# Eight-core transformer megakernel: ScalarE's function-table loads written by hand instead of placed by the compiler

## The chip, the cores and the metric

One Trainium2 chip, all 8 cores. The batch has 8 sequences and each core computes one of them from end to end; the cores exchange nothing. The metric is the device time of one launch in microseconds (us), which the slowest core sets. Each core has TensorE (PE, matrix products, with its weight loads shown as PEld), VectorE (DVE), ScalarE (ACT), GpSimd (POOL) and SyncE (SP, DMA issue). The engines run their own instruction streams in order and meet only at semaphores.

## The reference, cut to what matters

For x of shape (8, 512, 128), four residual blocks follow one another, each fed with a layer norm of x:

```
x = x + hyena(ln(x))          # projection, two rounds of long convolution by Fourier transform and gating
x = x + ffn2(ln(x))           # 2 layers: l2-normed, rotary, windowed attention (8 heads of 64, window 64), then
                              #   layer norm, h @ w1 + b1 -> a * gelu(g), @ w2 + b2
x = x + attention(ln(x))      # one head of 128; softmax over tril(Q K^T)/sqrt(128)
x = x + experts(ln(x))        # softmax gate, top 2 of 8, relu(x @ W1 + b1) @ W2 + b2
```

Three kinds of nonlinear function come from ScalarE's function tables: Exp (the softmax of the windowed attention, the softmax of the one-head attention, the gate), Gelu (the hidden layer of ffn2, exact form) and the plain ones (Square, Identity, Relu, copies). Exp lies in one table set, `exp_and_others`, and Gelu in another, `gelu_and_others`; the plain ones lie in both.

## The kernel before, in words

Tokens lie in 4 tiles of 128, or in 2 pairs of tiles. The work is cut into units, each a stage with a key: `("ex", (l, t, par))` is the exponentials of layer l, tile t and the even or odd heads. `PROGRAM` holds one order of units per engine, written out by hand, and each engine's block walks its own order and waits for semaphores that the others raise. Nothing else sets the order. The digits behind TensorE's units name the banks of its accumulator memory (PSUM, `ps`).

ScalarE's block walks the list "scalar" of `PROGRAM`. Its units that need a certain table set are these:

- `ex`: the exponentials of the windowed attention (line 889), one unit for 4 heads of one tile, 4 instructions. It waits for `pt_ps` (the buffer is free) and for `nmax` (VectorE has the negated row maximum, lines 1155 and 987).
- `w1`: Gelu on one third of the hidden layer of one pair (line 925). It waits for `w1_ps` (TensorE's product, line 497) and for `glu` (the buffer is free).
- `sc`: the exponentials of the one-head attention (lines 942 and 945). It waits for `nmax1`.
- `gate`: one small exponential (line 951). It waits for `gate_d`.

In that order the Exp and Gelu units come as: Exp for layer 0's tiles, Gelu (0,0), Gelu (0,1), Exp for layer 1, Gelu (1,0), Exp of `sc`, Gelu (1,1), Exp of the gate and everything after it. Before the change the source says nothing of tables; the compiler puts a load, shown as `ACT_TABLE_LOAD`, ahead of an instruction whose function the current set lacks. That gives 7 loads: one at the start and 6 switches.

How a wait is laid out matters here. When a unit asks for two semaphores, the wait asked for first rides on the unit's first instruction, and the other becomes a waiting instruction of its own ahead of it. The compiler's load goes directly ahead of the first instruction. So in `ex` the order before the change is: wait for `nmax`, load, first exponential (with the wait for `pt_ps`). In `w1` it is: wait for `glu`, load, first Gelu (with the wait for `w1_ps`). In `sc`, `gate` and the first `w1` there is a single wait, and it rides on the instruction behind the load.

Near the one switch from Gelu back to Exp inside the attention, the neighbours are these. On ScalarE: `sq` (Square of the product, line 853), then `ex` (1,0,0), then `xT` (1,1) (two casts, lines 839 and 840), `pt` (copy, line 899), `ex` (1,0,1). On TensorE: the transposes of `xT` (1,1) (line 606), `pt` (1,0,0) (line 657, waits for the exponentials), then `qkv` products (lines 487, 488 and 490), with `warm` units (line 517, matrix products of zeros into an unused bank) among them. On VectorE: `mx` (lines 1155 and 987, tile `nm`), `ssq` (line 1119), `xT`'s low half (line 987, tile `hT_lo`, waits for the two casts), then `rope` and `ssq` units back to back.

Of the kernel before, what the change touches and what calls it, by code (L numbers as in the profile page):

```python
# [313 lines left out]
def build(nc, packs, x_dram, pack_dram, out):  # L314
# [4 lines left out]
    with ctx:  # L319
# [116 lines left out]
        def of_pair(p):  # L436
            return slice(TP * p, TP * (p + 1))
# [358 lines left out]
        def _(act):  # L796
# [3 lines left out]
            def need(name):  # L800

                if name not in seen:
                    seen.add(name)
                    act.wait_ge(loaded[name], LOADED)

            act.dma_start(x[:, of_pair(1), :], x_rows[:, of_pair(1), :]).then_inc(x_in[1], 16)
            for name in BESIDE:
                act.dma_start(pack_sb[name], pack_dram[name]).then_inc(loaded[name], 16)

            for stage, key in program_of("scalar"):  # L810
                if stage == "split":

# [33 lines left out]
                elif stage == "sq":  # L846
                    l, t, n = key
                    act.wait_ge(sem["qkv_ps"], n_of("qkv_ps", key))
                    earlier = before("sq", key, 2)
                    if earlier:  # L850

                        act.wait_ge(sem["ss"], n_of("ss", earlier, 1))
                    activation(sq[:, n * HEADS:(n + 1) * HEADS, :].rearrange("p h d -> p (h d)"),  # L853
                               bank("qkv", key, "o"), ACT.Square).then_inc(sem["sq_sb"], 1)
                elif stage == "vc":
                    l, t = key
                    act.wait_ge(sem["qkv_ps"], n_of("qkv_ps", (l, t, 2)))
                    if l:

                        act.wait_ge(sem["av_ps"], n_of("av_ps", (l - 1, min(t + 1, T - 1))))  # L860
                    copy(vv[:, t, :, 0:DH], bank("qkv", (l, t, 2), "o").rearrange("p (h d) -> p h d", h=HEADS)).then_inc(
                        sem["v_sb"], 1)
                elif stage == "qkt":
                    l, t, n = key
                    act.wait_ge(sem["qkt_ps"], n_of("qkt_ps", key))
                    o = bank(stage, key, "T").rearrange("p (j q) -> p j q", q=P)
                    if n:
                        if l:

                            act.wait_ge(sem["sim_ps"], n_of("sim_ps", (l - 1, min(t + 1, T - 1))))  # L870
                        copy(kT[:, :, k_at(t):k_at(t) + P], o).then_inc(sem["qkT_sb"], 1)  # L871
                    else:
                        earlier = before("sim", (l, t), 2)
                        if earlier:

                            act.wait_ge(sem["sim_ps"], n_of("sim_ps", earlier))
                        copy(qT[ring("sim", (l, t))][:, :, :], o).then_inc(sem["qkT_sb"], 1)  # L877
                elif stage == "ex":
                    l, t, par = key
                    g = ring("sim", (l, t))  # L880
                    earlier = before("sim", (l, t), 2)
                    if earlier:

                        act.wait_ge(sem["pt_ps"], n_of("pt_ps", (*earlier, par)))
                    act.wait_ge(sem["nmax"], n_of("nmax", key))
                    o = bank("sim", (l, t), par)
                    for j in range(HEADS // 2):
                        h = 2 * j + par
                        last = activation(pr[g][:, par, j, :], o[:, j * FRAME:(j + 1) * FRAME], ACT.Exp,  # L889
                                          bias=nm[:, g, par, j:j + 1], scale=ss[:, ring("sim", (l, t), 4), 2, h:h + 1])  # L890
                    last.then_inc(sem["exp"], 1)
                elif stage == "pt":
                    l, t, par = key
                    earlier = before("sim", (l, t), 2)
                    if earlier:

                        act.wait_ge(sem["av_ps"], n_of("av_ps", earlier))
                    act.wait_ge(sem["pt_ps"], n_of("pt_ps", key))
                    copy(pT[ring("sim", (l, t))][:, par, :, :].rearrange("p j q -> p (j q)"),  # L899
                         bank(stage, key, "T")).then_inc(sem["pt_sb"], 1)  # L900
                elif stage == "ot":
                    act.wait_ge(sem["ot_ps"], n_of("ot_ps", key))
                    earlier = before(stage, key, 2)
                    if earlier:

                        act.wait_ge(sem["wo_ps"], n_of("wo_ps", earlier))
                    copy(oT[ring(stage, key)][:, :, :].rearrange("p j q -> p (j q)"),
                         bank(stage, key, "T")).then_inc(sem["oT_sb"], 1)
                elif stage == "fT":
                    l, p = key  # L910
                    need(f"ffn{l}")
                    act.wait_ge(sem["fT_ps"], n_of("fT_ps", key))
                    o = bank(stage, key, "T")[:, 0:CP]
                    for dst in (hn_parts[0][:, p, :], o):
                        activation(dst, o, ACT.Identity, bias=w[f"ln_b{l}"],
                                   scale=w[f"ln_g{l}"]).then_inc(sem["hn"], 1)
                elif stage == "w1":
                    l, p, j = key
                    n = HJ[j][1]
                    act.wait_ge(sem["w1_ps"], n_of("w1_ps", key, 2))  # L920
                    earlier = before("w1", key, 2)
                    if earlier:

                        act.wait_ge(sem["glu"], n_of("glu", earlier))
                    activation(gel[ring(stage, key)][0:n, :], bank(stage, key, "ag")[0:n, CP:2 * CP], ACT.Gelu,
                               bias=w[f"b1{l}"][0:n, 1, j:j + 1]).then_inc(sem["gelu"], 1)
                elif stage == "zT":
                    j, p = key
                    act.wait_ge(sem["zT_ps"], n_of("zT_ps", key))
                    copy(zT[j][0][:, cols(p)], bank(stage, key, "T")[:, 0:CP]).then_inc(sem["zT_sb"], 1)  # L930
                elif stage == "l1p":
                    p = key[0]
                    need("l1")
                    act.wait_ge(sem["l1p_ps"], n_of("l1p_ps", key, 2))
                    for n, dst in enumerate((l1q[:, p, :], l1k[:, cols(p)])):
                        activation(dst, bank(stage, key, "QK")[:, n * CP:(n + 1) * CP], ACT.Identity,
                                   bias=w["l1_bqk"][:, n:n + 1]).then_inc(sem["l1qk_sb"], 1)
                elif stage == "sc":
                    p = key[0]
                    act.wait_ge(sem["nmax1"], n_of("nmax1", key))  # L940

                    activation(l1m[p][:, 3, :], l1m[p][:, 1, :], ACT.Exp)
                    for n, t in enumerate(tiles(p)):
                        o = bank(stage, key, n)[:, 0:(t + 1) * P]
                        last = activation(o, o, ACT.Exp, bias=l1m[p][:, 1, n:n + 1], scale=L1_SCALE,
                                          accum_out=l1m[p][:, 2, n:n + 1])
                    last.then_inc(sem["exp1"], 1)
                elif stage == "gate":
                    p = key[0]
                    act.wait_ge(sem["gate_d"], n_of("gate_d", key))  # L950
                    activation(gm[p][:, 5, :], gm[p][:, 4, :], ACT.Exp).then_inc(sem["gate_exp"], 1)
                elif stage == "gT":
                    act.wait_ge(sem["gT_ps"], n_of("gT_ps", key))
                    copy(scT[:, cols(key[0])], bank(stage, key, "T")[0:E, 0:CP]).then_inc(sem["gT_sb"], 1)
                elif stage == "exA":
                    p, e = key
                    need("experts")
                    act.wait_ge(sem["exh_ps"], n_of("exh_ps", key))
                    earlier = before("exA", key, 4)
                    if earlier:  # L960

                        act.wait_ge(sem["exy_ps"], n_of("exy_ps", earlier))
                    for c in range(EH // P):
                        activation(eh[ring("exA", key, 4)][:, c, :], bank(stage, key, "h")[:, c * CP:(c + 1) * CP],  # L964
                                   ACT.Relu, bias=w["e_b1"][:, e, c:c + 1]).then_inc(sem["relu"], 1)
# [434 lines left out]
```

## Time and profile before

| | |
|---|---|
| median of 3 runs | 192.36 us (190.43, 192.36, 193.41) |
| profiled execution, own time | 190.62 us |
| profiled execution, span of the slowest core (core 3) | 187.5 us; all cores 186.1 to 187.5 us |
| busy time in the span | PE 165.5 (88%), PEld 142.4 (76%), DVE 139.2 (74%), ACT 107.5 (57%), POOL 67.5 (36%) |
| chain of work that ended last | PE 41%, DVE 39%, issue 6%, DMA 5%, ACT 5%, POOL 2% |

The profiled execution's own time is its span and 3.1 us around it. A core's span runs from its first to its last instruction. The chain of work follows the last instruction back to what released it, step by step. PE's busy share says little by itself, since matrix products are pipelined and the `warm` units count as busy.

### The profile page before, as it was taken

How to read it: one execution, taken by the hardware profiler on the slowest of the kernel's cores; microseconds unless marked ns; L12 is line 12 of the kernel's file. 1: busy time of each engine (PE TensorE's matmuls, PEld its weight loads, DVE VectorE, ACT ScalarE, POOL GpSimd, SP SyncE). 2: the span in 40 equal slices, each digit the busy share in tenths (PEclk: the TensorE clock that was granted, in tenths of full speed). 3: DMA queues.
4: the chain of work that ended last, by engine and by line, in shares of the span. 5: the costliest groups of instructions: out<-in, count | busy, mean ns of one | idle time of the engine just before them, and what ended most of it. 6: DMA issues, size and time to landing. Idle time of an engine off the chain costs nothing.

```text
span 187.5 us, 4271 instructions; the slowest of 8 cores (186.1 to 187.5 us)
## 1 busy us (share of the span) xinstructions
PE 165.5 (88%) x1524; PEld 142.4 (76%) x1524; DVE 139.2 (74%) x456; ACT 107.5 (57%) x243; POOL 67.5 (36%) x66
## 2 busy tenths in 40 slices
PE   6999767999889795998996998797999799999995
PEld 6788666777566673896984877576988599799995
DVE  4724657799999988349998899967567955978363
ACT  2122540565799586847449859499337836845450
POOL 0200981269785529503438348332012110010000
PEclk9999996999999999999998899999999999999999
DMA  5999996034001000000200050100000000000100
GB/s 102 278 323 335 325 344 212 4 75 99 2 3 28 0 3 2 3 0 0 62 0 0 3 115 3 30 0 3 0 3 0 0 0 5 0 0 0 33 0 28
DMA packets 3814, 11.38 MB, mean 61 GB/s; under 512 B 465, under 2 KB 1746, under 8 KB 3410
## 3 DMA queue, kind: packets, MB, share of 16 engines
q1 hardware_dynamic: 3376, 10.79, 19.4%
q10 hardware_dynamic: 418, 0.33, 0.7%
q8 instruction: 12, 0.20, 0.4%
q14 instruction: 8, 0.07, 0.1%
HBM read 8.99 MB, written 0.26 MB: 49 GB/s over the span
## 4 chain that ended last, share of the span: by engine, by line
PE 41%; DVE 39%; issue 6%; DMA 5%; ACT 5%; POOL 2%; SPq 1%; DVEq 0%; ACTq 0%; POOLq 0%
PE ps L791 8%; DVE ps L987 6%; DVE t L987 6%; DMA pack_dft<-in_dft 5%; DVE peak L1155 4%; DVE ss L1119 4%; PE ps L497 3%; PE ps L686 3%; DVE pack_dft L987 3%; PE ps L494 3%; PE ps L495 3%; PE ps L723 2%; DVE arena L987 2%; DVE pack_filters L987 2%; DVE pack_attn L1203 2%
## 5 line engine op out<-in xcount | busy, mean ns | idle before, releaser
L1372 POOL TENSOR_TENSOR ss<-ss,neg_half 128x8 f32<-128x8 f32 x16 | 26.1, 1640 | 21.2 <-DVE ss L1121 21.1
L517 PE MATMUL ps<-still 128*128 128x256 f32 x136 | 23.5, 323 | 1.5 <-DVE qT L980 1.5
L889 ACT ACTIVATE spectra<-ps,nm,ss 128x128 f32<-128x128 f32 x64 | 23.4, 475 | 0.8 <-DVE nm L987 0.8
L517 PEld LDWEIGHTS ps<-still 128*128 128x128 f32 x136 | 20.6, 222 | 2.1 <-DVE qT L980 1.5
L1341 POOL TENSOR_TENSOR rs<-rs,neg_half 128x2 f32<-128x2 f32 x8 | 5.7, 715 | 36.3 <-DVE rs L987 36.2
L964 ACT ACTIVATE pack_experts<-ps,pack_experts 128x256 f32<-128x256 f32 x32 | 12.7, 475 | 9.8 <-PE ps L497 8.2
L791 PE MATMUL ps<-pack_experts 128*128 128x128 f32 x128 | 16.0, 277 | 0.0
L791 PEld LDWEIGHTS ps<-pack_experts 128*128 128x128 f32 x128 | 15.0, 192 | 0.1
L657 PE MATMUL ps<-pack_permute,spectra 128*128 128x128 f32 x64 | 10.2, 284 | 3.0 <-ACT spectra L889 2.9
L853 ACT ACTIVATE sq<-ps 128x512 f32<-128x512 f32 x16 | 9.8, 610 | 3.8 <-PE ps L490 3.6
L1119 DVE TENSOR_REDUCE ss<-sq 128x8 f32<-128x512 f32 x16 | 10.9, 680 | 1.2 <-ACT sq L853 1.1
L487 PE MATMUL ps<-wqkv_hi,hT_hi 128*128 128x512 f32 x24 | 11.2, 468 | 0.4 <-ACT hT_hi L840 0.4
L1310 DVE SCALAR_TENSOR_TENSOR x<-ps,lg,x 128x128 f32<-128x128 f32 x32 | 9.7, 346 | 2.3 <-PE ps L791 2.1
L1155 DVE TENSOR_REDUCE peak<-ps 128x4 f32<-128x512 f32 x16 | 11.0, 685 | 0.0
L657 PEld LDWEIGHTS ps<-pack_permute,spectra 128*128 128x128 f32 x64 | 7.2, 143 | 4.9 <-ACT spectra L889 4.5
L490 PE MATMUL ps<-wqkv_hi,hT_lo 128*128 128x512 f32 x24 | 10.3, 428 | 0.6 <-DVE hT_lo L987 0.4
L899 ACT COPY pT<-ps 128x512 f32<-128x512 f32 x16 | 9.5, 623 | 1.3 <-PE ps L657 1.3
L488 PE MATMUL ps<-wqkv_lo,hT_hi 128*128 128x512 f32 x24 | 9.9, 415 | 0.0
L671 PE MATMUL ps<-vskew,pT 128*64 128x65 f32 x128 | 9.1, 224 | 0.8 <-issue 0.7
L871 ACT COPY arena<-ps 128x512 f32<-128x512 f32 x8 | 4.8, 599 | 8.8 <-PE ps L625 8.8
L671 PEld LDWEIGHTS ps<-vskew,pT 128*64 128x64 f32 x128 | 8.1, 138 | 2.3 <-issue 2.1
L647 PEld LDWEIGHTS ps<-arena,qT 64*64 64x64 f32 x256 | 7.0, 133 | 3.6 <-ACT qT L877 2.1
(217 smaller groups left out, 468.9 us busy)
## 6 DMA issues: line engine op xcount, KB each, us to landing
pack_experts<-in_experts SPq DMA_DIRECT2D x1, 2120.0 KB, 27.1
vskew<-arena SPq DMA_DIRECT2D x14, 130.0 KB, 2.3
pack_attn<-in_attn SPq DMA_DIRECT2D x1, 1280.0 KB, 15.2
pack_ffn<-in_ffn SPq DMA_DIRECT2D x2, 601.0 KB, 18.4
pack_attn<-in_attn SPq DMA_DIRECT2D x1, 1152.0 KB, 18.7
pack_filters<-in_filters SPq DMA_DIRECT2D x1, 768.0 KB, 7.6
pack_dft<-in_dft SPq DMA_DIRECT2D x1, 704.0 KB, 9.8
pack_rope<-in_rope SPq DMA_DIRECT2D x1, 640.0 KB, 11.3
```

The source lines that it names most:

```text
L487: mm(o, acts[0], weights[0], start=True, stop=False)
L490: return mm(o, acts[1], weights[0], start=False, stop=True)
L517: last = mm(o[:, 0:CP], still[:, 0:P], still[:, 0:CP], start=True, stop=True)
L657: last = tr(o[:, j * P:(j + 1) * P], src[:, par, j, :], ident)
L671: last = mm(o[q, j * (DH + 1):(j + 1) * (DH + 1)], weights[:, par, j, q], values[:, t, 2 * j + par, :], start=True, stop=True)
L791: last = mm(o[:, n * D:(n + 1) * D], eh[ring("exA", key, 4)][:, c, n * P:(n + 1) * P], w["e_w2"][:, e, c, :], start=c == 0, stop=c == EH / ...
L889: last = activation(pr[g][:, par, j, :], o[:, j * FRAME:(j + 1) * FRAME], ACT.Exp, bias=nm[:, g, par, j:j + 1], scale=ss[:, ring("sim", (l ...
L964: activation(eh[ring("exA", key, 4)][:, c, :], bank(stage, key, "h")[:, c * CP:(c + 1) * CP], ACT.Relu, bias=w["e_b1"][:, e, c:c + 1]).the ...
L987: return v.tensor_tensor(o, i0, i1, op)
L1119: v.reduce_sum(ss[:, g4, 0, of_heads], sq[:, of_heads, :], AX).then_inc(sem["ss"], 1)
L1155: v.tensor_reduce(peak[:, g, par, :], bank("sim", (l, t), par).rearrange("p (j k) -> p j k", k=FRAME), AX, ALU.max, negate=True).then_inc( ...
L1372: g_.tensor_tensor(ss[:, g4, 2, of_heads], ss[:, g4, 1, of_heads], neg_half[:, 0:HEADS], ALU.pow).then_inc(sem["rnorm"], 1)
```

## The change

A helper `load_set` writes the table load into ScalarE's stream, once for each change of set, and the units `ex`, `w1`, `sc` and `gate` call it ahead of their waits. One call stands at the start, behind ScalarE's three DMA issues. A load written by hand switches the compiler's own placing off, so these are all the loads there are. The order of units on every engine, all semaphores, buffers and all other instructions are the same.

```diff
+            loaded_set = []
+
+            def load_set(name):
+
+                if loaded_set[-1:] != [name]:
+                    loaded_set.append(name)
+                    nc.scalar.preload_act_table_set(name)
+
             act.dma_start(x[:, of_pair(1), :], x_rows[:, of_pair(1), :]).then_inc(x_in[1], 16)
...
+            load_set("exp_and_others")
             for stage, key in program_of("scalar"):
...
                     earlier = before("sim", (l, t), 2)
+                    load_set("exp_and_others")
                     if earlier:
 
                         act.wait_ge(sem["pt_ps"], n_of("pt_ps", (*earlier, par)))
                     act.wait_ge(sem["nmax"], n_of("nmax", key))
...
                     n = HJ[j][1]
+                    load_set("gelu_and_others")
                     act.wait_ge(sem["w1_ps"], n_of("w1_ps", key, 2))
...
                 elif stage == "sc":
                     p = key[0]
+                    load_set("exp_and_others")
                     act.wait_ge(sem["nmax1"], n_of("nmax1", key))
...
                 elif stage == "gate":
                     p = key[0]
+                    load_set("exp_and_others")
                     act.wait_ge(sem["gate_d"], n_of("gate_d", key))
```

## Rows read from the trace of the kernel before

**Rows 1.** Cores: span and mean granted TensorE clock of each core.

```profile
core 1: 186.8 us, clock 1.000
core 3: 187.5 us, clock 0.982
core 4: 187.5 us, clock 0.982
```

**Rows 2.** Groups by line, ScalarE: count, busy us, mean ns, idle before the group.

```profile
L889 ACT ACT_TABLE_LOAD x1 | 1.3, 1283 | 2.2 <-DVE nm L987 2.2
```

**Rows 3.** Timeline, ScalarE, core 3, first two loads: start us, us, work, [idle before].

```profile
2.42 1.28 ACT L819 ACT_TABLE_LOAD   x1 [2.42 <-issue]
...
77.02 0.59 ACT L899 COPY pT<-ps 128x512 f32<-128x512 f32 x1 [0.55 <-PE ps L657]
77.63 1.28 ACT L925 ACT_TABLE_LOAD   x1
```

**Rows 4.** Timeline, ScalarE, core 3, 95 to 102 us.

```profile
95.30 0.60 ACT L853 ACTIVATE sq<-ps 128x512 f32<-128x512 f32 x1 [0.48 <-PE ps L490]
98.09 1.28 ACT L889 ACT_TABLE_LOAD   x1 [2.19 <-DVE nm L987]
99.38 1.51 ACT L889 ACTIVATE spectra<-ps,nm,ss 128x128 f32<-128x128 f32 x4
100.77 0.36 ACT L839 CAST hT_hi<-ps 64x256 fp32r<-64x256 f32 x1
101.14 0.37 ACT L840 CAST hT_hi<-ps 64x255 fp32r<-64x255 f32 x1
```

**Rows 5.** Timeline, VectorE, core 3, the same stretch.

```profile
97.84 0.16 DVE L987 TENSOR_TENSOR nm<-peak,ss 128x4 f32<-128x4 f32 x1
...
100.58 0.16 DVE L987 TENSOR_TENSOR nm<-peak,ss 128x4 f32<-128x4 f32 x1
101.54 0.86 DVE L987 TENSOR_TENSOR hT_lo<-ps,hT_hi 64x256 fp32r<-64x256 f32 x2 [0.80 <-ACT hT_hi L840]
...
105.13 0.69 DVE L1119 TENSOR_REDUCE ss<-sq 128x8 f32<-128x512 f32 x1 [0.48 <-ACT sq L853]
```

**Rows 6.** Timeline, TensorE, core 3, the same stretch.

```profile
99.20 0.44 PE L606 MATMUL ps<-pack_permute,y 128*128 128x128 f32 x2 [0.43 <-DVE y L987]
100.95 0.88 PE L657 MATMUL ps<-pack_permute,spectra 128*128 128x128 f32 x4 [1.31 <-ACT spectra L889]
```

**Rows 7.** Timeline, ScalarE, core 3, the four later loads.

```profile
130.34 1.28 ACT L925 ACT_TABLE_LOAD   x1
...
141.54 1.28 ACT L942 ACT_TABLE_LOAD   x1
143.59 0.20 ACT L942 ACTIVATE l1m<-l1m 128x2 f32<-128x2 f32 x1 [0.77 <-DVE l1m L1239]
...
146.05 1.28 ACT L925 ACT_TABLE_LOAD   x1
147.54 0.48 ACT L925 ACTIVATE pack_ffn<-ps,pack_ffn 128x256 f32<-128x256 f32 x1 [0.20 <-PE ps L497]
...
157.60 1.28 ACT L951 ACT_TABLE_LOAD   x1
```

**Rows 8.** Busy time from 101 to 105 us: core 1, core 3, core 4.

```profile
core 1: us, PE busy (x) PEld busy (x) DVE busy (x) ACT busy (x) POOL busy (x), PEclk, DMA share, GB/s
101.00:105.00 4.00, 3.91 (x20) 3.01 (x21) 3.27 (x7) 3.81 (x10) 2.21 (x2) 1.00 0.00 0
...
101.00:105.00 4.00, 4.00 (x13) 3.27 (x14) 2.99 (x6) 3.08 (x8) 2.14 (x2) 0.57 0.00 0
...
101.00:105.00 4.00, 3.27 (x18) 2.49 (x19) 3.06 (x8) 3.81 (x11) 2.89 (x3) 1.00 0.00 0
```

**Rows 9.** Chain of work that ended last, core 3: start us, us, what.

```profile
98.09 1.28 ACT L889
...
130.34 0.91 ACT L925
```

## The prediction

> **What bounds the kernel now.** I read the spans of the cores first. They lie within 1.4 us of each other, three cores share the longest, 187.5, and a core that kept its full clock ends at 186.8 [rows 1]. So what counts is a gain on every core, not on one. The chain of waits puts 41% on TensorE, 39% on VectorE and 5% on ScalarE (table above). ScalarE is busy 57% of the span, so a shorter ScalarE stretch is worth something only where another engine stands still for it. I then looked for the table loads, in the groups by line [rows 2], and for what stands before and behind each in ScalarE's timeline [rows 3, 4, 7]. Last I read the timelines of VectorE and TensorE around the one load that moves [rows 5, 6].
>
> **The change, load by load.** It removes no load and adds none. The order of Exp and Gelu units calls for one set at the start and six switches before as after, and each costs 1.28 us [rows 3, 4, 7]. What can change is when a load starts. Written ahead of its unit's waits, it starts when the previous instruction ends, so it gains what ScalarE idled before the load, and at most the load's own length.
>
> - The first load stands at 2.42, behind the three DMA issues [rows 3]. Its place is the same. Nothing.
> - The Gelu load at 77.63 starts 0.02 us after the copy ends (77.02 + 0.59 = 77.61) [rows 3]. There is no idle time to use. Nothing.
> - The four later loads are at 130.34, 141.54, 146.05 and 157.60 [rows 7]. At 141.54 the wait for VectorE comes behind the load (0.77 us idle, then the exponential), and at 146.05 the wait for TensorE does (0.20 us). These loads are ahead of their decisive waits already. I read the timeline around the other two as well: each load starts within 0.02 us of the end of its predecessor. At 130.34 and 146.05 a wait for `glu` does stand ahead of the load, but that buffer came free long before. Nothing, four times.
> - The Exp load at 98.09 is the exception. Square ends at 95.90 (95.30 + 0.60), then ScalarE idles 2.19 us for `nmax`, and the load begins only when that has come [rows 2, 4]. The view names `nm` as what ended the idle time, and `nm` ends at 98.00 (97.84 + 0.16) [rows 5]. After the change the load runs from 95.90 to 97.19, which is 0.8 us before `nm` is there. It is hidden whole, and the exponentials start near 98.11 instead of 99.38.
>
> So one load of seven leaves ScalarE's path, 1.28 us, and it does lie on the chain that ended last [rows 9]. The cover that hides it is the 2.19 us in which ScalarE waits for VectorE. Were it shorter than 1.28, the remainder would come back.
>
> **How much of the 1.28 us reaches the end.** Two engines stood still for these exponentials.
>
> VectorE stood 0.80 us at 100.74 (100.58 + 0.16) until the two casts of `xT` were done, then took `hT_lo` at 101.54 [rows 5]. The casts follow the exponentials in ScalarE's queue. With the load gone they could start at 99.49, but they also need TensorE's transposes, which end at 99.64 (99.20 + 0.44) [rows 6]. So they run from about 99.66 for 0.36 and 0.37 us [rows 4], and end near 100.40. VectorE is busy with `nm` until 100.74 and goes on without a break: its gain is the gap, 0.80 us less a few hundredths of hand-over, 0.78. It cannot be more, since all that VectorE does between 97.84 and 100.74 hangs on nothing that moved. What is late next is VectorE itself.
>
> TensorE stood 1.31 us until its transposes of the exponentials at 100.95 [rows 6]. It starts them near 99.68 and gains 1.27.
>
> Behind this point I see no gap of VectorE before 122 on core 1 other than this one. On core 3 there is a second, 0.48 us before `ssq` at 105.13 [rows 5]. From there both cores run the same work at the same distance up to the end. So the smaller of the two gains passes on, VectorE's: **0.78 us**. TensorE's extra half microsecond turns into idle time before its next transposes of keys, which wait for VectorE and GpSimd.
>
> **The second gap and the clock.** In the 4 us from 101 core 3 was granted 0.57 of the clock, so TensorE was at the 1.2 GHz level for most of it, after doing almost nothing between 99.64 and 100.95. It issued 13 products where core 1, at 2.4 GHz, issued 20 [rows 6, 8]. That made Square late and opened the 0.48 us gap. Core 1 had the same idle time and kept its clock, and so did core 4 [rows 8], so the drop is not certain even now. The change closes the idle time before it to almost nothing (99.64 to 99.68). I expect no drop here any more. With the drop or without it, core 3 gains VectorE's second gap too, because Square is 1.27 us earlier: 0.80 + 0.48 = 1.28 us. Core 4 has no drop here and the same span of 187.5. It gains 0.78 alone and then sets the end. **Sum: 187.5 - 0.78 = 186.7 us for the slowest core.**
>
> **The Trainium skill, weighed.** The rows show a switch of 1.28 us, with its predecessor ending 0.02 us before and the exponential starting 0.01 us behind it (98.09 + 1.28 = 99.37, then 99.38) [rows 3, 4]. The Trainium skill, "ScalarE: Activation LUTs", section What ACT_TABLE_LOAD costs, gives 1283 ns for the load, where the trace agrees, and about 1380 ns of drain besides, 2.66 us for every switch; no drain of that size shows in these rows. An estimate by that page: hoisted to 95.90 the switch would last until 98.56, the casts would end at 100.69 (98.56 + 1.39 + 0.74), and the sum would still be 0.78, but with 0.05 us to spare in place of 0.34. The same page, section What happens when an exp ACTIVATE runs, says that the compiler places a load right before the ACTIVATE that needs it. What speaks against the change is how this trace bears that out: right before the instruction is already ahead of the wait that rides on it, in five of six switches.
>
> **Rivals.**
> - *More.* The slowest core of the next execution is one like core 3, with both gaps, or VectorE finds slack I don't see: 1.28 us. For it: three of eight cores had a drop here. Against: core 4. Own time 189.3.
> - *All switches gain.* If every load stood behind its waits, as the plain reading of the skill's rule has it, the change would also take the 0.91 us at 130.34 off the chain [rows 9]: 0.78 + 0.91 = 1.7 us, own time 188.9. Against it: 0.77 and 0.20 us of idle time behind two loads, none before [rows 7].
> - *Nothing.* The change does not do what it says where it would count. Another wait at `ex` or `xT`, hidden until now, holds the casts until 101.5. Against it: VectorE's wait names the casts, and their other input is there at 99.64. Own time 190.6.
> - *Slower.* TensorE's idle time is not removed but moved, to stretches between 107 and 112 where it now waits for VectorE by up to 0.5 us more, and the clock drops somewhere behind that, in the experts, where TensorE's products are on the chain. The price is that of core 3's stretch at full exposure: 43% of 4 us, 1.7 us [rows 8]. It decides from the point where it costs more than the 0.78 gained. Net 0.9 us slower, own time 191.5. Against it: I saw the granted clock stay full from 107 on in all cores, though VectorE sets TensorE's pace there today.
>
> **How the numbers follow.** The profiled execution took 190.62 us, which lies 1.74 below the median of the three runs, 192.36, and near the fastest, 190.43. Of the four executions shown the middle is (190.62 + 192.36) / 2 = 191.49. The forecast is 0.78 less: 190.7 us (against the profiled execution's own time, 189.8). Chances: forecast 0.55; more 0.17; all switches 0.04; nothing 0.13; slower 0.11. The range runs from the fastest execution less the larger gain, 190.43 - 1.28 = 189.15, rounded down to 189.0, to the slowest execution with nothing gained, 193.4. That covers every case but the ends of the last two and the switch rival, under 2 in 10. By 2%, which is about what a measurement of this kernel can tell from no change, everything here is the same: 2% is 3.8 us, more than twice any gain or loss worked out. Faster 0.02, same 0.95, slower 0.03.
>
> **What would show it.** In the changed kernel's ScalarE timeline: a load within 0.05 us of Square's end, near 95.9, and the first exponential within 0.05 us of `nm`'s end, with no load between them. In VectorE's: no gap before `hT_lo`, which starts near 100.8. In TensorE's: transposes (line 657) near 99.7 and full clock from 101 to 105 on all cores. The loads near 77.6, 130, 141, 146 and 157 still start at once behind their predecessors. Everything from 106 on comes about 0.8 us earlier on a core like core 1. I would be wrong if a gap of about 0.8 us opened again between 102 and 120 on VectorE, if the load still started with `nm`, or if the stretch behind 160 grew.

## The result, and the profile after

The changed kernel took 190.65 us (median of 21 executions, 189.31 to 191.71). The kernel before, on the same chip in the same session, took 191.38 us (21 executions, 190.35 to 194.21). The quotient of these two medians is 0.9962; the ratio on record is 0.9954, with a 95% interval of 0.9933 to 0.9974. That is a small gain of 0.5 to 1.3 us, well inside the 2% that counts as no difference. The forecast was 190.7 us and a gain of 0.78 us. Some executions of these kernels fall into a slower state, in which the cores of one die are granted a lower clock, and the times and ratios given for the experiments leave them out.

The cores' spans in the profiled execution (own time 190.32 us) look like no gain at all. The columns are span and mean granted TensorE clock.

```profile
core 1: 187.9 us, clock 0.982
core 3: 185.8 us, clock 1.000
core 4: 186.8 us, clock 0.982
```

The slowest core is 0.4 us longer than before [rows 1]. To see the change, one has to take the early part out, which it does not touch. I take as a mark the start of `nm` for unit `ex` (1,0,0), the last VectorE instruction ahead of the load that moves, and measure from there to the end of the span. (Line numbers are 9 to 13 higher in the changed kernel; its loads stand at line 812, in the helper.) Here is that instruction on core 1 of the changed kernel, in VectorE's timeline (start us, us, work):

```profile
99.92 0.17 DVE L1000 TENSOR_TENSOR nm<-peak,ss 128x4 f32<-128x4 f32 x1
```

From it to the end are 187.9 - 99.92 = 88.0 us. Core 3 below has the mark at 97.73 and the same distance, 88.0. All eight cores of the changed kernel have 88.0, within 0.05. In the kernel before, five cores have 88.9, as core 1 with 186.8 - 97.92 = 88.9:

```profile
97.92 0.16 DVE L987 TENSOR_TENSOR nm<-peak,ss 128x4 f32<-128x4 f32 x1
```

The three cores whose clock dropped near 101 us have 89.6 to 89.7, as core 3 with 187.5 - 97.84 = 89.66 [rows 5]. So behind the mark the change gains 0.9 us on an undisturbed core and 1.5 to 1.6 us on one that had the drop. Ahead of the mark a core took 97.2 to 98.6 us in the kernel before, and 97.5 to 100.8 us in the two profiled executions of the changed kernel. Core 1 lost its time there.

ScalarE's timeline, core 3 of the changed kernel, answers to [rows 4] (start us, us, work, and in brackets the idle time before):

```profile
95.18 0.60 ACT L862 ACTIVATE sq<-ps 128x512 f32<-128x512 f32 x1 [0.47 <-PE ps L490]
95.80 1.28 ACT L812 ACT_TABLE_LOAD   x1
97.99 1.50 ACT L899 ACTIVATE spectra<-ps,nm,ss 128x128 f32<-128x128 f32 x4 [0.91 <-DVE nm L1000]
99.56 0.37 ACT L848 CAST hT_hi<-ps 64x256 fp32r<-64x256 f32 x1
99.94 0.37 ACT L849 CAST hT_hi<-ps 64x255 fp32r<-64x255 f32 x1
```

The load starts 0.02 us behind Square and ends 0.91 us before the exponentials start. The wait for `nm` stands between them, and the exponentials follow the end of `nm` by 0.09 us. VectorE, the same core, answers to [rows 5]:

```profile
97.73 0.17 DVE L1000 TENSOR_TENSOR nm<-peak,ss 128x4 f32<-128x4 f32 x1
...
100.47 0.16 DVE L1000 TENSOR_TENSOR nm<-peak,ss 128x4 f32<-128x4 f32 x1
100.55 0.85 DVE L1000 TENSOR_TENSOR hT_lo<-ps,hT_hi 64x256 fp32r<-64x256 f32 x2
...
103.56 0.67 DVE L1132 TENSOR_REDUCE ss<-sq 128x8 f32<-128x512 f32 x1
```

Both gaps are gone, the 0.80 before `hT_lo` and the 0.48 before `ssq`. TensorE answers to [rows 6]:

```profile
99.09 0.44 PE L606 MATMUL ps<-pack_permute,y 128*128 128x128 f32 x2 [0.44 <-DVE y L1000]
99.55 0.66 PE L657 MATMUL ps<-pack_permute,spectra 128*128 128x128 f32 x4
```

Its 1.31 us of idle time is gone too. The six other loads of the order still stand at once behind their predecessors. Four of them, on ScalarE of core 3, answer to [rows 7]:

```profile
128.65 1.28 ACT L812 ACT_TABLE_LOAD   x1
...
139.83 1.28 ACT L812 ACT_TABLE_LOAD   x1
141.88 0.20 ACT L954 ACTIVATE l1m<-l1m 128x2 f32<-128x2 f32 x1 [0.77 <-DVE l1m L1252]
144.34 1.28 ACT L812 ACT_TABLE_LOAD   x1
...
155.87 1.28 ACT L812 ACT_TABLE_LOAD   x1
```

The wait of 0.77 us behind the load at 139.83 is still there to the hundredth. From the last `nm` of the windowed attention to the end of the span both kernels take 60.3 to 60.4 us, 60.36 in the middle. The whole gain therefore lies between the mark and that point: 28.54 us before on an undisturbed core, 27.65 us after.

The chain of work that ended last gives ScalarE 3% in place of 5%, though it is the chain of another core than before, core 1.

### The profile page after: what moved, and what is told of

Read it like the earlier page. It is cut to its first block, busy times and chain, and to the rows that moved or that the text cites. A ratio compares the mean times of both kernels' runs of the same rounds, so it can differ in the third digit from the quotient of the medians.

```text
span 187.5 us, 4271 instructions; the slowest of 8 cores (185.5 to 187.9 us)
## 1 busy us (share of the span) xinstructions
PE 165.0 (88%) x1524; PEld 142.0 (76%) x1524; DVE 139.0 (74%) x456; ACT 107.5 (57%) x243; POOL 67.5 (36%) x66
## 4 chain that ended last, share of the span: by engine, by line
PE 43%; DVE 41%; issue 7%; ACT 3%; POOL 2%; DMA 2%; DVEq 0%; ACTq 0%; POOLq 0%
PE ps L791 8%; DVE ps L1000 7%; DVE t L1000 6%; DVE ss L1132 5%; DVE peak L1168 4%; PE ps L497 3%; PE ps L686 3%; DVE pack_dft L1000 3%; PE ps L494 3%; PE ps L495 3%; PE ps L723 2%; DVE arena L1000 2%; DMA x<-in_x 2%; PE ps L517 2%; DVE pack_filters L1000 2%
## 5 line engine op out<-in xcount | busy, mean ns | idle before, releaser
L812 ACT ACT_TABLE_LOAD x7 | 9.0, 1283 | 2.5 <-issue 2.4
```

## The experiments

**My theory** was that one load of seven left the path and that VectorE's gap alone decided how much of it arrived. **The rivals** were that other switches gain as well, that TensorE or the clock sets the amount, and that a switch costs more than its 1.28 us (the drain). Ten kernels ran, the last of them the changed kernel once more. Distances are from the mark to the end of the span unless told otherwise, and each is read from one profiled execution with its eight cores.

### Undo the one load that moved

```diff
                     earlier = before("sim", (l, t), 2)
-                    load_set("exp_and_others")
                     if earlier:
                         act.wait_ge(sem["pt_ps"], n_of("pt_ps", (*earlier, par)))
                     act.wait_ge(sem["nmax"], n_of("nmax", key))
+                    load_set("exp_and_others")
```

> All tables by hand and ahead of the waits as in the changed kernel, but the Exp load of ex (1,0,0) alone goes behind its two waits. My theory: this is the kernel before. Exponentials start 1.54 us after nm, VectorE has its 0.8 us gap before hT_lo again, nm to the end is 88.9 us, and 89.6 on the cores where the clock drops near 101, which comes back on some. Ratio to before 1.000 within 0.002. Rival, that writing the loads by hand or moving the others is what helped: 88.0 to 88.4 us, ratio 0.996.

Measured: 190.7 us (median of eight executions) beside 190.7 for the kernel before, ratio 1.0034 (0.9978 to 1.009), an interval wider than the 0.002 that I had named. The distance is back at 88.9 on five cores and at 89.1 to 89.2 on two. One core, 4, has 89.6 and this row in the window of 101 to 105 us (us, PE, PEld, DVE, ACT and POOL busy, granted clock, DMA share, GB/s):

```profile
101.00:105.00 4.00, 4.00 (x15) 3.14 (x14) 3.27 (x7) 2.88 (x7) 1.93 (x2) 0.57 0.02 4
```

On the two cores with 89.1 to 89.2 the excess lies behind the last `nm`. So the place of this one load holds the whole effect, and with it undone the clock drop can occur again. That the loads are written by hand does nothing by itself.

### Undo the others too much

```diff
@@ w1, sc and gate, each
-                    load_set(...)
                     act.wait_ge(...)
+                    load_set(...)
```

> All tables by hand: the Exp load of the attention stays ahead of its waits as in the changed kernel, the five other switches go behind all waits of their unit. Measured from VectorE's nm of ex (1,0,0) to the end of the core's span: 88.9 in the kernel before (89.6 on cores with the clock drop at 101), 88.0 in the changed one. My theory: the five loads gained nothing because the compiler had put them ahead of the wait that decides. Then putting them behind costs about 0.9 us at Gelu (1,0), 1.3 at the one-head exponentials, 1.3 at Gelu (1,1), 0.1 at the gate and 0 at Gelu (0,0): 90.5 to 91.6 us from nm to the end, and 1.5 to 2.7 us slower than the kernel before. Rival, that the place of these loads doesn't matter since they are covered by other engines anyway: 88.0 us and 0.9 us faster than before.

Measured: two executions of 194.75 and 196.78 us, beside 190.7 for the kernel before. That is 4 to 6 us slower, more than the 1.5 to 2.7 us that I had expected. ScalarE, core 3:

```profile
129.88 1.28 ACT L812 ACT_TABLE_LOAD   x1 [0.92 <-PE ps L497]
143.10 1.28 ACT L812 ACT_TABLE_LOAD   x1 [2.06 <-DVE l1m L1252]
147.88 1.28 ACT L812 ACT_TABLE_LOAD   x1 [1.59 <-PE ps L497]
161.30 1.28 ACT L812 ACT_TABLE_LOAD   x1 [0.79 <-DVE gm L1000]
```

Now each load has its wait in front of it. Core 0, which had no drop behind the mark, takes 91.67, and 91.67 - 88.0 = 3.65 us. How the loads share this can be read from how late each unit comes after the mark, against core 0 of the changed kernel. The first Gelu of (1,0) is 0.88 late. The one-head exponentials are 2.17 late, but VectorE's step behind them (RECIPROCAL of `l1m`) only 1.72, so 0.45 us of slack took up part of that load. Behind Gelu (1,1) it is 2.9, and behind the gate 3.66. This is the first VectorE instruction that waits for the gate's exponential, first core 0 of the changed kernel, then core 0 here:

```profile
157.28 0.17 DVE L1299 TENSOR_SCALAR gm<-gm 128x2 f32<-128x2 f32 x1 [0.78 <-ACT gm L964]
...
161.19 0.17 DVE L1299 TENSOR_SCALAR gm<-gm 128x2 f32<-128x2 f32 x1 [1.55 <-ACT gm L964]
```

So the four loads cost 0.9, 0.8, 1.2 and 0.8 us. I had put 1.3 on the second and 0.1 on the gate, and the two errors nearly cancelled in the sum. These positions matter, then, and the compiler's placing already had them right. My forecast ruled out the rival of "all switches gain" for that reason.

Seven of the eight cores take 93.0 to 93.2 instead of 91.67, which I had not expected. The window of 148 to 155 us, first core 0, then core 3 (columns as above):

```profile
148.00:155.00 7.00, 5.19 (x43) 4.71 (x43) 3.56 (x14) 3.98 (x9) 1.10 (x2) 1.00 0.00 0
...
148.00:155.00 7.00, 6.22 (x29) 5.46 (x28) 2.88 (x9) 2.84 (x5) 0.82 (x1) 0.51 0.00 0
```

Core 3 issued 29 products where core 0 issued 43, at a granted clock of 0.51, the 1.2 GHz level nearly throughout. Ahead of this stretch TensorE stands still for longer than in the changed kernel, on core 3 for 0.92 us before a product at 145.91 where it was 0.18. Seven cores then had a drop, at 1.3 to 1.5 us each. Core 0 stood still as long (0.93 us) and kept its clock, so that the idle time is the cause is argued from the order of events. This is my "slower" rival as a mechanism: a drop there does occur, and I priced it at 1.7. None of the 16 profiled cores of the changed kernel had it, and its idle times there are as before.

### Lengthen the hidden load: two, then three

```diff
                     load_set("exp_and_others")   # before it, at ("ex", (1, 0, 0)) alone:
+                    if (l, t, par) == (1, 0, 0):
+                        for other in ('natural_log_exp_and_others',):                    # two loads
+                        for other in ('natural_log_exp_and_others', 'gelu_and_others'):  # three loads
+                            load_set(other)
```

> The changed kernel with two loads in place of one ahead of ex (1,0,0) (another set, then Exp's): 2.57 us where ScalarE has 2.2 us to wait. My theory (VectorE's gap decides, TensorE has slack): exponentials 0.65 us after nm in place of 0.26, TensorE's transposes 0.4 later, hT_lo still about 2.82 after nm because the casts end just in time, nm to the end 88.0 to 88.1 us. Rival, that TensorE's earlier start is what counted: 88.4 us.

> Three loads ahead of ex (1,0,0), 3.85 us. My theory: exponentials 1.94 us after nm, which is 0.40 later than in the kernel before; hT_lo 4.1 after nm; nm to the end 89.3 us on cores without the clock drop, 89.9 to 90.0 with it, and the drop appears again since TensorE is idle for 1.7 us. Rival, that something other than the exponentials' start sets hT_lo: under 89.

Two loads: 88.0 to 88.2, as with one. ScalarE and VectorE of core 0:

```profile
95.87 0.60 ACT L862 ACTIVATE sq<-ps 128x512 f32<-128x512 f32 x1 [0.48 <-PE ps L490]
96.49 2.57 ACT L812 ACT_TABLE_LOAD   x2
99.07 1.50 ACT L902 ACTIVATE spectra<-ps,nm,ss 128x128 f32<-128x128 f32 x4
...
98.41 0.16 DVE L1003 TENSOR_TENSOR nm<-peak,ss 128x4 f32<-128x4 f32 x1
...
101.23 0.85 DVE L1003 TENSOR_TENSOR hT_lo<-ps,hT_hi 64x256 fp32r<-64x256 f32 x2
```

The exponentials start 0.5 us after `nm` ended, TensorE's transposes are 0.4 us later than in the changed kernel, and nothing is lost: `hT_lo` still follows with no gap. So what TensorE gained beyond VectorE's part is worth nothing here. VectorE sets the amount.

Three loads: 89.3 on four of the undisturbed cores (89.4 and 89.6 on two more, with the excess behind the last `nm`), worse than the kernel before. Core 0:

```profile
96.22 3.86 ACT L812 ACT_TABLE_LOAD   x3
...
102.25 0.85 DVE L1003 TENSOR_TENSOR hT_lo<-ps,hT_hi 64x256 fp32r<-64x256 f32 x2 [1.19 <-ACT hT_hi L849]
```

The gap is 1.19 where the kernel before had 0.80, and the end is 89.3 - 88.9 = 0.4 later than there. The difference of gaps arrives one for one. Two cores (2 and 6) had a clock drop between 101 and 106 us again and took 90.1.

These two also settle the drain. The loads took 2.57 us for two and 3.86 for three, 1.29 each, with the neighbours 0.01 to 0.02 us away. The Trainium skill, "ScalarE: Activation LUTs", section What ACT_TABLE_LOAD costs, has about 1380 ns of drain on top of 1283 ns for every switch to a different set. Here the 1283 ns agree and no drain shows, in single or in consecutive switches. The two-load kernel has nearly the stretch of 2.66 us that I had worked out by that page of the Trainium skill, and the gain was the same as with one load, as I had worked out too.

### Fill TensorE's idle time, leave the load alone

The kernel before, with two more `warm` units between `xT` (1,1) and `pt` (1,0,0):

```diff
-WARM, WARM_EACH = 34, 4
+WARM, WARM_EACH = 36, 4
-         ... sim.15 w2.6 warm.0 xT.4 pt.7
+         ... sim.15 w2.6 warm.0 xT.4 warm.0 warm.0 pt.7
```

> The kernel before (the compiler's loads) with two more warm units on TensorE between the transposes of xT (1,1) and those of pt (1,0,0), 0.9 us of the 1.3 us in which it stood still. Seven of the 24 core spans with the Exp load behind its wait (before, Exp alone behind, three loads) had the clock drop near 101; none of the 16 with it hidden did. My theory: the drop comes from that idle time, its 0.66 us is a cost of its own, and the 0.8 us gap of VectorE is another. Then here no core drops near 101, VectorE's gap before hT_lo stays, and nm of ex (1,0,0) to the end is 88.9 us on all eight cores. Rival, that the drop comes from something else in the stretch: one or more of eight cores near 101 again, 89.6 us.

The seven in that text is a miscount: up to there, six of 24 core spans in kernels with the exponentials that late had a drop near 101 us (three in the kernel before, one with the load put back, two with three loads). Measured: TensorE and VectorE, core 0:

```profile
100.21 0.71 PE L517 MATMUL ps<-still 128*128 128x256 f32 x4
100.88 0.66 PE L657 MATMUL ps<-pack_permute,spectra 128*128 128x128 f32 x4
...
101.48 0.86 DVE L987 TENSOR_TENSOR hT_lo<-ps,hT_hi 64x256 fp32r<-64x256 f32 x2 [0.79 <-ACT hT_hi L840]
```

The gap of 0.79 stays and the distance is 88.9 on six cores, 89.05 on two. No core drops near 101. So the 0.9 us belong to the load: they stay lost when the idle time is filled. That the 0.7 us of a dropped core belong to TensorE's idle time fits too, but one look at eight cores does not exclude chance, since six in 24 would leave eight cores alone once in ten times. Two things speak for it beside this. With three loads, written by hand and ahead of the wait, TensorE stood still for 1.7 us and two of eight cores dropped; with two it was 0.4 us and none did. And over all profiled kernels with the load hidden or the idle time filled it is none of 72 cores.

### Where VectorE's path can be shortened

The square sums of one tile over one head of eight, which leaves out the norms of the other seven:

```diff
+                    some = slice(n * HEADS, n * HEADS + 1) if key == (1, 1, 1) else of_heads
-                    v.reduce_sum(ss[:, g4, 0, of_heads], sq[:, of_heads, :], AX).then_inc(sem["ss"], 1)
+                    v.reduce_sum(ss[:, g4, 0, some], sq[:, some, :], AX).then_inc(sem["ss"], 1)
```

> The changed kernel with one of VectorE's row sums, ssq (1,1,1), taken over one head in place of eight (the norms of seven heads of one tile are left stale), which takes about 0.6 us off VectorE some 6 us behind the load. My theory: VectorE is what the stretch from 97 to 120 is bound by, and TensorE has 0.4 us to spare: first to last nm of layer 1 falls from 27.65 by 0.4 to 0.6 us. Rival, that VectorE's lost gap is only followed by another limit (ScalarE or TensorE) at the same place: less than 0.2 us.

```profile
97.69 0.17 DVE L1000 TENSOR_TENSOR nm<-peak,ss 128x4 f32<-128x4 f32 x1
97.77 0.22 DVE L1133 TENSOR_REDUCE ss<-sq 128x1 f32<-128x64 f32 x1
...
100.11 0.16 DVE L1000 TENSOR_TENSOR nm<-peak,ss 128x4 f32<-128x4 f32 x1
100.19 0.85 DVE L1000 TENSOR_TENSOR hT_lo<-ps,hT_hi 64x256 fp32r<-64x256 f32 x2
```

VectorE, core 3: the instruction took 0.22 instead of 0.68 us. It stands right behind the mark and 2 us behind the start of the load, not 6 as that text has it. Of the 0.46 saved, 0.14 was lost again ahead of the next `y` instruction, which takes TensorE's product, and the stretch from the mark to the last `nm` fell from 27.65 to 27.33. The rest, 0.32, reached the end. The change left VectorE as the bound of this stretch. The size was below the 0.4 to 0.6 us that I had expected, since the instruction itself gave only 0.46 and part of it went into that wait.

### Load still earlier

```diff
+                    if key == (0, 1, 2):          # right behind the last Gelu of the pair
+                        load_set("exp_and_others")
```

> The changed kernel with the Exp load as early as it can stand: right behind the last Gelu of (0,1), ahead of the copy of qT and of Square. Theory: a load placed where ScalarE doesn't wait is paid. The copy of qT comes 1.3 us later, the scores too, nm of ex (1,0,0) is 5.1 to 5.3 us behind that Gelu in place of 3.98, and from the Gelu to the end it is 92.4 to 93.2 us in place of 92.0, so most or all of the gain is lost. Rival, that any place ahead of the wait is as good: 92.0 us.

```profile
95.52 0.48 ACT L936 ACTIVATE pack_ffn<-ps,pack_ffn 85x256 f32<-85x256 f32 x1
96.02 1.28 ACT L812 ACT_TABLE_LOAD   x1
97.31 0.59 ACT L886 COPY qT<-ps 128x512 f32<-128x512 f32 x1
...
100.23 1.16 ACT L899 ACTIVATE spectra<-ps,nm,ss 128x128 f32<-128x128 f32 x3 [1.83 <-DVE nm L1002]
```

ScalarE, core 0. The load now delays the copy of `qT`, which TensorE's scores need (TensorE waits 0.67 us for it), and VectorE's row maximum waits 0.40 us for the scores. The mark comes 4.46 us after the start of that Gelu, in place of 3.98. From the Gelu to the end it is 92.5, where the changed kernel has 92.0 and the kernel before 92.9. About half the gain is gone. I had expected the mark to come later still, at 5.1 to 5.3. Here the load belongs into the last idle time ahead of its unit, not simply early.

### Gelu ahead of a copy

In ScalarE's order `pt w1` became `w1 pt` at the switch near 129 us, the one that my rival of all switches had in view.

```diff
-         ... pt pt pt ex fT pt w1 w1 w1 ot ot zT l1p sc
+         ... pt pt pt ex fT w1 pt w1 w1 ot ot zT l1p sc
```

> The changed kernel with one more swap in ScalarE's order: w1 (1,0,0) with its Gelu load ahead of the last pt copy of layer 1. TensorE's product for it is there 0.39 us before the load ends now (129.55 against 129.93 on a core where the kernel before has it at 130.3). Expected: first Gelu of (1,0) 4.2 us after the last nm in place of 4.57, the copy 1.9 us later, which av has room for; last nm to the end 60.0 us in place of 60.36. Rival, that the late copy holds av, the normalisations and the product behind: 60.6 to 61.5 us. Ratio to before 0.994 by theory, 0.997 to 1.002 by the rival.

```profile
127.81 1.28 ACT L812 ACT_TABLE_LOAD   x1
129.22 0.48 ACT L936 ACTIVATE pack_ffn<-ps,pack_ffn 128x256 f32<-128x256 f32 x1
129.60 0.58 ACT L909 COPY pT<-ps 128x512 f32<-128x512 f32 x1
130.06 1.05 ACT L936 ACTIVATE pack_ffn<-ps,pack_ffn 128x256 f32<-128x256 f32 x2
```

189.64 us (median of five executions) beside 190.49 for the kernel before, ratio 0.9951 (0.9882 to 1.0019). The first Gelu comes 0.4 us sooner after the last `nm` (4.18 in place of 4.57), but the next one now waits behind the copy, and the end comes 0.0 to 0.1 us sooner (60.22 to 60.38, in place of 60.36, where I had expected 60.0). On the chain of waits that load showed 0.91 us [rows 9]; little of that was to be had by order.

### Fill the early idle time, and the change again

With the load gone from the path, what still separates the cores is the stretch near 30 us. I added five `warm` units there, beside the order of the last experiment.

```diff
-         cvB.34 warm.7 warm.0 hyO.1 warm.2 warm.3 warm.7 xT.0 ...
+         cvB.34 warm.7 warm.0 warm.0 warm.0 warm.0 hyO.1 warm.2 warm.3 warm.7 warm.7 warm.7 xT.0 ...
-WARM, WARM_EACH = 34, 4
+WARM, WARM_EACH = 39, 4
```

> The changed kernel with the swap of Gelu and copy (0.1 us by the trace) and five more warm units where TensorE stands still early on: three before hyO (1.9 us idle now), two before xT (1.0 to 1.4 us idle). In the profiled executions so far 31 of 56 cores had the clock at its lower level somewhere from 24 to 38 us, which makes nm of ex (1,0,0) come anywhere from 97.2 to 100.8. My theory: those drops come from this idle time as the one near 101 did; with it filled hardly any core drops there, nm comes at 97.2 to 98.2 on all, the slowest core's span is 186.2 or less, ratio to before 0.988 to 0.992. Rival, that they come from idle time elsewhere or from the loads of data in flight then: half the cores still drop, ratio 0.994 to 0.997 as for the changed kernel.

> The changed kernel itself beside the last one, on the same chip and against the same runs of before. Expected ratio 0.9954 within 0.003, nm of ex (1,0,0) to the end 88.0 us on every core, no clock drop near 101.

The "31 of 56" in the first text is a miscount as well. It was 44 of 80 then, and with the second run of the change it is 47 of 88 profiled cores without this fill that had an early drop (the kernel before 5 of 8, the change 5 of 8 and 3 of 8). Here TensorE's timeline in the changed kernel, core 0, at the two places:

```profile
28.84 0.68 PE L596 MATMUL ps<-arena,pack_permute 128*128 128x128 f32 x4 [1.89 <-DVE arena L1000]
...
32.33 0.44 PE L606 MATMUL ps<-pack_permute,y 128*128 128x128 f32 x2 [1.38 <-DVE y L1028]
```

and with the fill, core 3:

```profile
28.45 0.71 PE L517 MATMUL ps<-still 128*128 128x256 f32 x4
29.00 0.60 PE L596 MATMUL ps<-arena,pack_permute 128*128 128x128 f32 x4
```

The windows of 29 to 40 us, first core 1 of the changed kernel, then core 5 with the fill:

```profile
29.00:40.00 11.00, 9.36 (x44) 8.20 (x45) 7.35 (x30) 3.07 (x7) 2.94 (x3) 0.69 0.23 81
```

```profile
29.00:40.00 11.00, 10.39 (x66) 8.82 (x66) 8.11 (x32) 4.53 (x11) 3.03 (x3) 1.00 0.24 83
```

With the fill all eight cores kept the full clock throughout. The mark lies at 97.6 to 98.5 us and the slowest core is core 5 with 186.4 us, both a little above what I had expected (98.2 and 186.2). The time is 189.0 us (ten executions), ratio 0.9917 (0.9874 to 0.9959). The changed kernel, run again in the same way, took 189.7 us (twelve executions), ratio 0.996 (0.9924 to 0.9996), which repeats the first result. Its distance was 88.0 on four cores and 88.1 to 88.2 on the other four, where I had expected 88.0 on all, and no core dropped near 101.

The intervals of the two overlap, so that the filled version beats the change by its times alone is not shown. What is shown is the clock: in the timed executions 76 of 80 core spans had it whole with the fill, 54 of 96 in the change, 92 of 176 in the kernel before. The mean over the executions of the slowest core's span was 187.35 us with the fill, 187.55 in the change and 188.33 before.

So full clock on nearly every core bought little at the end, and there are two reasons. The fill has a price. Among the cores with the full clock throughout, the median span was 186.1 us with the fill and 185.6 in the second run of the change, and the mean of all cores' spans was 186.27 with it and 186.06 without. And an execution still ends with one late core: the mean of the slowest is 1.1 us above the mean of all (187.35 and 186.27). In three of the ten executions that was a core that still had a drop (187.7 to 188.6 us), in two others a core at full clock (187.3 and 189.1). The filled version beats the kernel before, and its median is the lowest of those with more than two executions. Since the swap of `w1` and `pt` gave about 0.1 us in its own run, what there is of a difference should be the fill's. That is argued, not measured apart.

## Why the prediction was right, point by point

- **Which load moves.** Right. One load of seven, from 0.09 us behind `nm` to 0.02 us behind Square, hidden whole. The exponentials follow `nm` by 0.09 us, where I had said within 0.05. The six others stand where they stood, and pushing four of them back behind their waits cost 3.65 us and, on seven cores, a clock drop besides, which shows that the placing before had them ahead already.
- **Who decides the amount.** Right: VectorE. With two loads TensorE gave up 0.4 us and the end did not move. With three, VectorE's gap was 0.4 longer than in the kernel before and the end as much later. A shorter VectorE instruction moved the end of the stretch.
- **The size of VectorE's term: too small.** The term was "the gap, 0.80 us less a few hundredths of hand-over, 0.78", and it measured 0.89. The sign of the hand-over was wrong. I took `hT_lo` to follow the end of `nm`, 0.16 us after its start. In the rows above it starts 0.08 us after `nm` has started (100.47, then 100.55). With nothing left to wait for, it starts while `nm` still runs, so the true loss was 0.80 plus that 0.08 that the gap's count leaves out. Taken from the mark, `hT_lo` starts after 3.70 us before and 2.82 after, 0.88 less, and VectorE keeps that distance up to the end.
- **The second gap.** Right that it goes with the first. On core 3 I summed 0.80 + 0.48 = 1.28, and it was 89.66 - 88.04 = 1.6. So the visible gap of 0.48 is not all that a drop costs: against core 1, core 3 was 0.57 late at the `ssq` behind that gap, by the same uncounted 0.08, and 0.67 late from its `mx` at 110.28 on. The sentence that both cores run the same work at the same distance from the second gap on was therefore not quite right.
- **The clock near 101 us.** Right: no drop in any core of any kernel with the load hidden. The test with `warm` units and the load left alone, and the one with three loads, point to the idle time and not to the load's place as what it hangs on.
- **The slowest core's span.** The forecast of 186.7 was 187.9. The distance behind the mark was shorter than I had summed; core 1's mark lay at 99.92, after an early drop. I had read the spread of spans as given and not asked where in the span it arises. The median was near the forecast because the base, 191.49, was near 191.38 and the gain near the 0.73 between the medians. That they agree within 0.05 us is in part luck: the base came from four executions, and by the ratio the gain is 0.9. Given the interval of 0.5 to 1.3 us, the times alone could not have told 0.78 from 0.89. The mark could.
- **The rivals.** "Nothing" and "all switches" fell on the traces. "More" is what the cores with the drop gained, 1.5 to 1.6 us where it had 1.28, but it took such a core for the slowest, and core 1, which ended last, was none. "Slower" didn't come about, though the kernel with four loads behind their waits showed its price, 1.3 to 1.5 us where I had 1.7.
- **The rule of the Trainium skill.** By my estimate its drain would have left the sum unchanged, and the two loads that stand in for it did leave the distance at 88.0. The drain itself does not show here. Where the compiler places a load stands in the Trainium skill, "ScalarE: Activation LUTs", section Step-by-step: what each stage is for ("right before this ACTIVATE"), one section below the one that I named, and the traces agree: the load at 98.09 is followed 0.01 us behind its end by the exponential [rows 4], and the waits of 0.77 and 0.20 us stand behind their loads [rows 7].

One thing stays open. Of cores with the same idle time some drop and some don't (core 1 and core 3 before [rows 8]), and no trace here tells them apart. Also, a recorded full clock does not say that TensorE ran at it from the start. In the second run of the change core 7 came to 188.8 us with 1.000 recorded throughout, and its VectorE was 3.3 us late already at 16 us. The trace shows what it waited for: TensorE's products between 7 and 14 us took nearly twice as long as on the other cores. The same eight products of zeros, first core 6, then core 7:

```profile
7.23 1.20 PE L517 MATMUL ps<-still 128*128 128x256 f32 x8
```

```profile
8.00 2.06 PE L517 MATMUL ps<-still 128*128 128x256 f32 x8
```

From 9 to 12 us core 6 issued 25 products and core 7 issued 13. The latest core of the kernel with four loads behind their waits, whose mark came at 100.76, shows the same 13. So some of what looks like spread at full clock is TensorE at half its pace near the start, which the `warm` units added here don't reach.

## What to carry to other kernels

Look for a table load behind an idle time, not for table loads: the bracket on the load's own row says whether it stands behind its wait. Only such a load gains, at most the smaller of its length and that idle time, and what arrives is the gap it leaves on the engine that is the bound. Try the last idle time ahead of its unit first, neither behind the wait nor in front of work that others need. When cores differ more than the change gains, measure from the last instruction ahead of it.

## What the hardware showed that I had not expected

- The granted clock falls behind idle stretches of TensorE that look harmless, on some cores and not on others, and the price depends on the place: 0.7 us near 101 us (six of 24 cores, behind 1.3 to 1.7 us of idle time), 1.3 to 1.5 us between 148 and 158 us (seven of eight cores, with four loads behind their waits). Near 30 us a drop goes with marks up to 2.3 us later than on cores of the same execution without one (99.92 and 97.6), or costs nothing: in the second run of the change two cores with a drop had their marks at 97.47 and 97.63, where the earliest without one was at 97.50.
- With products of zeros in the idle stretches no profiled core dropped in those places. In the timed executions 4 of 80 core spans still had less than the full clock. The products cost the cores that would have kept their clock about 0.5 us (median spans 186.1 and 185.6).
- TensorE can run at half its pace near the start of an execution while the record shows 1.000 (13 products in 3 us in place of 25), and that core then ends 3 us late.
- Table loads of different sets follow one another without a break: 2.57 us for two, 3.86 for three.
- A VectorE instruction with nothing left to wait for starts 0.08 us after a predecessor of 0.16 us has started.
